# One block instead of three: stages of an eight-core attention and expert kernel joined by waits on the last users of their memory

### Which function is being tuned?

```python
x = L0_attn_hidden_states                                   # (4, 1024, 128)
x = x + 0.5 * ffn(layernorm(x), Wr, W1, b1, W2, b2)         # 8 experts, 2 of them per token
x = x + attn(layernorm(x), Wq, Wk, Wv, Wo)                  # 16 heads of 64, 4 key and value heads, causal
x = x + 0.5 * ffn(layernorm(x), Wr, W1, b1, W2, b2)

def ffn(xf, Wr, W1, b1, W2, b2):
    probs = softmax(xf @ Wr); top_v, top_i = top_k(probs, 2)
    gates = top_v / sum(top_v)
    cw = sum(gates[:, :, None] * one_hot(top_i, 8), axis=1)
    for e in range(8):
        h = relu(xf @ W1[e] + b1[e])                        # 128 -> 512
        out = out + cw[:, e:e + 1] * (h @ W2[e] + b2[e])    # 512 -> 128
    return out
```

### Which lines change?

The three blocks become one, and the three lists one list. All eight PSUM banks are taken once; the hidden products, the expert sums, the scores, the values and the items of each stage get fixed numbers among them. Where a stage is the first to write a bank that a stage before it used, PE waits on that bank's last reader. The SBUF tiles of the stages lie over each other at fixed offsets, and the second layer's tiles lie where projection weights, the first queries and a free tail lay; the first writers wait on the last users. The memset of ones for the second half of the keys and values (`set_ones`) becomes an entry of the list with waits of its own. In the list the first three hidden products of the second layer stand between the last three value products of attention; before, they stood behind the barrier. SyncE's wait-and-issue list is the old lists one behind the other.

```diff
-    def begin(self, banks):
-        self.order, self.banks, self.count = [], banks, 0
-        self.blocks.append(self.order)
+    def use(self, banks):
+        self.banks, self.count = banks, 0
...
+LAST_ITEM = 62
+LAYER_H = ((0, 1, 2), (4, 0, 3))
+LAYER_Y = ((3, 4, 5), (5, 1, 2))
+SCORE_BANKS, VALUE_BANKS = (4, 1), (2, 5)
+LAYER_ITEMS, ATTENTION_ITEMS = (6, 7), (6, 7, 0, 3)
+LAST_HIDDEN = [max(m for m in range(2 * HSTEPS) if m % H_BANKS == k) for k in range(H_BANKS)]
+LAST_SUM = [max(E for E in range(HALVES * EXPERTS) if E % Y_BANKS == k) for k in range(Y_BANKS)]
...
     def attention(self):
-        self.begin((2, 3, 4, 5))
+        self.use(ATTENTION_ITEMS)
...
+        self.do("ones", 1)
         for n in range(-1, len(STEPS)):
             if n >= 0:
                 self.do("scores", n)
+            if n == LAST_ITEM:
+                self.use(LAYER_ITEMS)
...
-        for n in range(len(STEPS) - ATT_LAG, len(STEPS)):
+        for k, n in enumerate(range(len(STEPS) - ATT_LAG, len(STEPS))):
+            self.do("hidden", 2 * HSTEPS + k)
+            self.do("lower", 2 * HSTEPS + k)
             self.do("values", n)
 
     def second_layer(self):
-        self.begin((6, 7))
...
-        for n in range(FFN_LAG[2]):
+        for n in range(ATT_LAG, FFN_LAG[2]):
             self.do("hidden", 2 * HSTEPS + n)
             self.do("lower", 2 * HSTEPS + n)
...
         def set_ones(pool, half):
 
+            if half == 1:
+                pool.wait_ge(h_used, 2 * HSTEPS)
+                pool.wait_ge(acc_done, 2 * ADDS)
...
         def pe_item(pe, x):
-            dst = now.bank[x.bank]
+            dst = bank[x.bank]
             if x.turn >= 1:
 
                 pe.wait_ge(item_free[x.bank], x.turn)
+            elif x.bank in LAYER_H[0]:
+
+                pe.wait_ge(h_lower, LAST_HIDDEN[LAYER_H[0].index(x.bank)] + 1)
+            elif x.bank in LAYER_Y[0]:
+
+                pe.wait_ge(gated_ready, LAST_SUM[LAYER_Y[0].index(x.bank)] + 1)
...
-            if m >= H_BANKS:
+            k = m - 2 * HSTEPS
+            if 0 <= k < H_BANKS:
+
+                at = LAYER_H[1][m % H_BANKS]
+                if at in SCORE_BANKS:
+                    pe.wait_ge(exp_done, len(STEPS) - 1 + SCORE_BANKS.index(at))
+                else:
+                    pe.wait_ge(item_free[at], TURNS[at])
+            elif m >= H_BANKS:
 
                 pe.wait_ge(h_lower, m - H_BANKS + 1)
...
+            if j == EXPERTS:
+
+                act.wait_ge(item_done, max(x.n for x in plan.items if x.kind in ("K", "Q", "V")) + 1)
+                act.wait_ge(s_done, LAST_STEP[1, KV_HEADS - 1] + 1)
...
-                block = first.enter_context(nc.Block())
...
-                block = second.enter_context(nc.Block())
...
-            block = third.enter_context(nc.Block())
...
+        with nc.Block() as block:
```

More of the change, by code:

```diff
@@ L1 @@
+import math
 from contextlib import ExitStack
@@ L361, in macaron_kernel @@
         raw = sb("raw", [P, 2 * RAW * FF])
+        bank = [kept.enter_context(nc.psum_tensor(f"ps{n}", [P, CHUNK], F32)) for n in range(8)]
         now.w1_raw = raw[:, 0:RAW * FF].rearrange("p (r f) -> p r f", r=RAW)
@@ L438, in gate_landed, with weights_of, hidden_bank, sum_bank @@
             return gate_in[c][e // (EXPERTS // len(gate_in[c]))], 16
+        def weights_of(c, e):
+            return now.w[c // HALVES][e]
+        def hidden_bank(m):
+            return bank[LAYER_H[m // (2 * HSTEPS)][m % H_BANKS]]
+        def sum_bank(E):
+            return bank[LAYER_Y[E // (HALVES * EXPERTS)][E % Y_BANKS]]
         def ring(m):
@@ L816, in dve_gated @@
                 dve.wait_ge(*done("lastT", c - 1))
-            nc.vector.scalar_tensor_tensor(out=now.gated[:, e % 2, 0:width], in0=now.ps_y[E % Y_BANKS][:, 0:width],
+            nc.vector.scalar_tensor_tensor(out=now.gated[c // HALVES][:, e % 2, 0:width], in0=sum_bank(E)[:, 0:width],
                                            scalar=b2[:, e:e + 1], in1=gate_of(c, e), op0=ALU.add,
@@ L1043, in pe_second @@
             if f == 0:
-                if EXPERTS * c + e >= Y_BANKS:
-                    pe.wait_ge(gated_ready, EXPERTS * c + e - Y_BANKS + 1)
+                E = EXPERTS * c + e
+                if 0 <= E - HALVES * EXPERTS < Y_BANKS:
+                    at = LAYER_Y[1][E % Y_BANKS]
+                    if at in SCORE_BANKS:
+                        pe.wait_ge(exp_done, len(STEPS) - 1 + SCORE_BANKS.index(at))
+                    else:
+                        last = SLOTS_Q * KV_HEADS - 1 + VALUE_BANKS.index(at)
+                        pe.wait_ge(out_taken, last)
+                        pe.wait_ge(sums_taken, last)
+                elif E >= Y_BANKS:
+                    pe.wait_ge(gated_ready, E - Y_BANKS + 1)
                 pe.wait_ge(w2_lower, split_of(c, e) + 1)
             pe.wait_ge(h_lower, s + 1)
[L1051 to L1054, removed]
+            fs, out, w = slice(f * P, (f + 1) * P), sum_bank(EXPERTS * c + e)[:, 0:width], weights_of(c, e)
+            h_hi, h_lo = now.h_hi[c // HALVES], now.h_lo[c // HALVES]
+            nc.tensor.matmul(out, w[2][:, fs], h_hi[:, r, 0:width], start=(f == 0), stop=False)
+            nc.tensor.matmul(out, w[2][:, fs], h_lo[:, r, 0:width], start=False, stop=False)
+            nc.tensor.matmul(out, w[3][:, fs], h_hi[:, r, 0:width], start=False,
                              stop=(f == FSL - 1)).then_inc(h_used, 1)
@@ L1062, in pe_scores @@
                 pe.wait_ge(exp_done, n - 1)
+            elif SCORE_BANKS[n] in LAYER_H[0]:
+                pe.wait_ge(h_lower, LAST_HIDDEN[LAYER_H[0].index(SCORE_BANKS[n])] + 1)
+            else:
+                pe.wait_ge(gated_ready, LAST_SUM[LAYER_Y[0].index(SCORE_BANKS[n])] + 1)
             if g == 0 and kt == 0:
@@ L1084, in pe_values @@
             u = i * KV_HEADS + g
-            out = now.ps_v[u % 2]
+            out = bank[VALUE_BANKS[u % 2]]
             if g == 0 and i in (0, 2) and kt in (0, TPC):
@@ L1093, in pe_values @@
                 pe.wait_ge(sums_taken, u - 1)
+            elif kt == 0 and VALUE_BANKS[u] in LAYER_H[0]:
+                pe.wait_ge(h_lower, LAST_HIDDEN[LAYER_H[0].index(VALUE_BANKS[u])] + 1)
+            elif kt == 0:
+                pe.wait_ge(gated_ready, LAST_SUM[LAYER_Y[0].index(VALUE_BANKS[u])] + 1)
             pe.wait_ge(exp_done, n + 1)
@@ L1368, in macaron_kernel, with overlay, take @@
-        with ExitStack() as third:
-            sb = buffers(third)
-            now.w = w_kept + [[sb(f"{w}_{e}f2", [P, FF], F32R) for w in ("w1_hi", "w1_lo", "w2_hi", "w2_lo")]
-                              for e in range(KEPT, EXPERTS)]
-            width = CHUNKS[2] * P
-            now.acc = sb("acc_f2", [P, width])
-            now.h_hi, now.h_lo = (sb(f"{n}_f2", [P, FFN_LAG[2] + 1, width], F32R) for n in ("h_hi", "h_lo"))
-            now.gated = sb("gated_f2", [P, 2, width])
-            now.bank = dict(zip((6, 7), ffn_banks(banks(third), "f2")))
-            block = third.enter_context(nc.Block())
+        def overlay(start):
+            end = start
+            def take(name, shape, dt=F32):
+                nonlocal end
+                size = (2 if dt == BF16 else 4) * math.prod(shape[1:])
+                t, end = nc.alloc_sbuf_tensor_at(name, shape, dt, offset=end), -(-(end + size) // 32) * 32
+                return t
+            return take
@@ new lines, in macaron_kernel @@
+        nq, nk = HEADS * HEAD, KV_HEADS * 2 * HEAD
+        now.wq_raw = raw[:, 0:nq]
+        now.wk_raw = raw[:, nq:nq + nk].rearrange("d (g e) -> d g e", g=KV_HEADS)
+        now.wv_raw = raw[:, nq + nk:nq + nk + KV_HEADS * HEAD]
+        own_start = -(-nc.sbuf_base // 32) * 32
+        take = overlay(own_start)
+        now.wq_hi, now.wq_lo = (take(f"wq_{x}", [P, HEADS * HEAD], F32R) for x in ("hi", "lo"))
+        now.wk_hi, now.wk_lo = (take(f"wk_{x}", [P, KV_HEADS, 2 * HEAD], F32R) for x in ("hi", "lo"))
@@ new lines, in macaron_kernel @@
+        now.wv_hi, now.wv_lo = (take(f"wv_{x}", [P, KV_HEADS * HEAD], F32R) for x in ("hi", "lo"))
+        half_start = own_start + 7 * 4 * FF
+        take = overlay(half_start)
+        now.max_rows = take("max_rows", [P, SLOTS_Q, P], F32R)[MAX_AT:MAX_AT + HEADS]
+        take = overlay(half_start)
+        now.k_low = [take("k_low0", [HEAD + 1, KV_HEADS, CHUNK], F32R)]
+        now.k_twice = [take("k_twice0", [P, KV_HEADS, CHUNK], F32R)]
+        now.v_hi = [take("v_hi0", [P, TPC, KV_HEADS, VC], F32R)]
@@ new lines, in macaron_kernel @@
+        now.v_lo = [take("v_lo0", [P, TPC, KV_HEADS, HEAD], F32R)]
+        now.neg_max = take("neg_max", [P, SLOTS_Q, HEADS])
+        now.q_both = [take("q_both0", [P, 2, HEADS, P], F32R)]
+        q_start = half_start + 4 * (2 * KV_HEADS * CHUNK + TPC * KV_HEADS * (VC + HEAD) + SLOTS_Q * HEADS)
+        layer_start = q_start + 4 * 2 * HEADS * P
+        take = overlay(layer_start)
+        now.w1_last = take("w1_last_f1", [P, RAW, FF])
```

(135 more changed lines are left out.)

255 lines of the change are left out of this document (44 added, 211 removed).

### Where does the old version spend its time?

The page is one execution under the profiler, slowest core; times in us unless marked ns, Lnnn a source line. Parts: engine busy times, 40 slices in busy tenths (PEclk is TensorE's granted clock), DMA queues, the critical chain, the costliest instruction groups (busy, mean ns, idle before and its releaser), DMA issues. The chain is left out here.

```text
span 326.8 us, 5088 instructions; the slowest of 8 cores (321.6 to 326.8 us)
## 1 busy us (share of the span) xinstructions
PE 302.1 (92%) x1638; PEld 238.1 (73%) x1638; DVE 242.1 (74%) x594; ACT 195.6 (60%) x404; POOL 145.1 (44%) x140
## 2 busy tenths in 40 slices
PE   6979998999899998789999999989999989979995
PEld 4657885788678866466687777656776669969994
DVE  3778899869788796997888887705467247987674
ACT  1625564363767323579658867799779846534551
POOL 2416567370211114604447865787656622531022
PEclk9779899999999999999799999999999999998999
DMA  5992820720203400103000300000000410000600
GB/s 122 274 291 66 216 65 11 228 69 2 67 1 99 95 0 12 53 3 65 3 0 0 67 1 2 0 2 2 0 1 2 96 36 3 0 2 4 146 0 19
DMA packets 14843, 17.36 MB, mean 53 GB/s; under 512 B 2080, under 2 KB 11488, under 8 KB 14560
## 3 DMA queue, kind: packets, MB, share of 16 engines
q1 hardware_dynamic: 13680, 16.58, 19.5%
q10 hardware_dynamic: 1136, 0.44, 0.7%
HBM read 14.56 MB, written 0.33 MB: 46 GB/s over the span
## 5 line engine op out<-in xcount | busy, mean ns | idle before, releaser
L533 ACT ACTIVATE h_hi_f<-ps_hf 128x512 fp32r<-128x512 f32 (+1 forms) x128 | 62.5, 491 | 75.9 <-PE ps_hf L921 75.7
L465 POOL TENSOR_TENSOR probs_lo<-probs,probs_hi 128x512 fp32r<-128x512 f32 (+1 forms) x69 | 80.6, 1179 | 51.9 <-ACT probs_hi L545 28.7
L797 DVE SCALAR_TENSOR_TENSOR h_lo_f<-ps_hf,h_hi_f 128x512 fp32r<-128x512 f32 (+1 forms) x128 | 69.9, 553 | 22.0 <-ACT h_hi_f L533 21.5
L544 ACT ACTIVATE probs<-ps_s 128x512 f32<-128x512 f32 x80 | 44.8, 559 | 28.0 <-PE ps_s L1078 14.3
L545 ACT ACTIVATE probs_hi<-ps_s 128x512 fp32r<-128x512 f32 x80 | 44.6, 557 | 0.0
L751 DVE CUSTOM_DVE_ANT_0 ps_i<-ps_i,mask_q 128x512 f32<-128x512 f32 x48 | 33.1, 720 | 4.5 <-PE ps_i L985 4.4
L881 POOL TENSOR_TENSOR acc_f<-acc_f,shared 128x512 f32<-128x512 f32 x10 | 13.2, 1321 | 42.9 <-DVE shared L817 42.9
L1073 PE MATMUL ps_s<-q_both,k_twice 128*128 128x512 f32 x80 | 30.8, 385 | 1.4 <-ACT probs_hi L545 1.3
L1098 PE MATMUL ps_v<-probs_hi,v_hi 128*66 128x512 f32 x80 | 31.6, 395 | 0.0
L1074 PE MATMUL ps_s<-q_max,k_low 65*128 65x512 f32 x80 | 30.1, 376 | 0.0
L1102 PE MATMUL ps_v<-probs_lo,v_hi 128*66 128x512 f32 x80 | 30.1, 376 | 0.0
(11 more groups left out here) (266 smaller groups left out, 733.2 us busy)
## 6 DMA issues: line engine op xcount, KB each, us to landing
gate_all<-gate_rows SPq DMA_DIRECT2D x8, 512.0 KB, 4.5
w_later<-in_w SPq DMA_DIRECT2D x8, 256.0 KB, 7.5
q_max<-q_both SPq DMA_DIRECT2D x4, 512.0 KB, 5.1
gate_all<-gate_rows SPq DMA_DIRECT2D x8, 256.0 KB, 5.3
raw<-in_w SPq DMA_DIRECT2D x7, 256.0 KB, 7.5
w_last_f<-in_w_last SPq DMA_DIRECT2D x7, 256.0 KB, 7.7
raw<-in_wq SPq DMA_DIRECT2D x1, 512.0 KB, 6.6
shared<-in_wo SPq DMA_DIRECT2D x1, 512.0 KB, 3.8
```

The costliest lines, as they stand in the source:

```text
L465: ops.tensor_tensor(now.probs_lo[:, n % ATT_LAG, some], now.probs[:, n % ATT_LAG, some], now.probs_hi[:, n % ATT_RING, some].bitcast(F32), ...
L533: nc.scalar.activation(now.h_hi[:, ring(m), 0:width], now.ps_h[m % H_BANKS][:, 0:width], ACT.Relu).then_inc(relu_done, 1)
L544: nc.scalar.activation(now.probs[:, n % ATT_LAG, some], now.ps_s[n % 2][:, some], ACT.Exp, scale=SCALE)
L797: nc.vector.scalar_tensor_tensor(out=now.h_lo[:, ring(m), 0:width], in0=now.ps_h[m % H_BANKS][:, 0:width], scalar=0.0, in1=now.h_hi[:, rin ...
```

### How long did it take before?

| what | value |
|---|---|
| time, median of 3 | 328.23 us (327.18 to 328.38) |
| the profiled execution's own time | 328.55 us |
| its span, the slowest core (core 7) | 326.8 us (the cores: 321.6 to 326.8) |
| mean granted clock of TensorE, cores 0 to 3 and 4 to 7 | 0.987 and 0.979 |
| PE busy | 302.1 us, 92% |
| DVE busy | 242.1 us, 74% |
| ACT busy | 195.6 us, 60% |
| POOL busy | 145.1 us, 44% |

### What did the forecast say?

TensorE, busy 92% of the span, was taken to bound the kernel, with DVE the limit behind the first seam. Gains of 0.9 + 1.3 = 2.2 us turned 328.2 into 326.0 us, range 324.6 to 327.5.

### What happened to the run time?

Faster: a run takes 1.3% less time than it did.

The changed kernel is faster, beyond the noise: 324.04 us (median of four; 321.70 to 325.08) against 327.89 us, a ratio of 0.9866 with a 95% interval of 0.9833 to 0.9900. A second timing with more rounds gave 0.9884 (0.9849 to 0.9920), 325.18 us against 328.67 us. The ratios are estimated from the fast runs and are not the quotients of these medians, which would be 0.9883 and 0.9894. The forecast was 326.0 us with a range of 324.6 to 327.5: the direction was right, the forecast gain was little more than half of the measured one.

A forecast was written before the change was run, and what follows sets the result against it.

The forecast's parts named there:

- First seam: From first expert layer into attention: PE's transposes no longer wait for DVE's last gated product, closing DVE's gap; about 0.9 us gained.
- Second seam: From attention into the second layer: early hidden products remove 1.58 us of PE gaps, some 0.25 us new waiting; about 1.3 us gained.
- the sum of 0.9 + 1.3 = 2.2 us: Both seams' gains lie on PE's or DVE's path to the end, so they add: 328.2 becomes 326.0 us.
- The feared slow case: End of attention: early relus and splits delay last copies and output moves, last norm over 3 us late; 330 us, slower 0.05.

### Why the direction was right and the size was too small

The main cause of the outcome is that the waits at the two places where blocks met are gone. With both barriers and the old order put back on the new memory places, the kernel was as slow as before (ratio 0.9990, 0.9959 to 1.0021). With the first barrier alone put back it kept a ratio of 0.9930 (0.9915 to 0.9945), and with the second barrier and the old order 0.9982 (0.9959 to 1.0006), which its time alone does not tell from no gain; the full change had 0.9866 and, timed again, 0.9884. At an equal granted clock (one slope through the spans of all cores, 2.6 us for each 0.01 of mean clock) the cores of the changed kernel were 3.35 us shorter than before, and the two parts measured by themselves sum to 3.5 us, each known to about 0.2 us.

**First seam, from the first expert layer into attention: "DVE's gap counts, about 0.9 us".** Right in mechanism, and 0.2 us too small. TensorE idled 1.12 us and DVE 0.99 us; after the change PE starts the transposes 0.23 us behind the last product, and DVE takes them with no gap. From the last product of the layer to the ninth scores product the cores without half clock (a TensorE clock of 1.2 instead of 2.4 GHz) took 25.06 us before and 23.98 us after, 1.08 us less. By size alone that lies between the two gaps. That DVE's was the one to count is shown by what follows: behind the seam DVE was busy for 3.97 of 4 us before and after, PE for 2.10 and 2.08. Counted from start to start, PE had lost 1.28 us, which is more than was gained: 1.51 us from the start of its last product, the row below, to that of the transposes at 127.01, less the usual 0.23.

```profile
125.50 0.39 PE L1054 MATMUL ps_yf<-h_hi_f,w_lo_7f 128*128 128x512 f32 x1
```

**Second seam, from attention into the second expert layer: "1.58 us of gaps less 0.25 us of new waiting, 1.3 us".** Right in mechanism, too small in size: the stretch from the last scores product to the second layer's first expert sum shrank from 8.18 to 6.59 us, a gain of 1.59 us. Both of the terms were mis-sized. The bracket in a timeline row counts PE's idle time from the modelled end of the product before. But products of 256 columns are 0.28 us long in the rows and start every 0.12 us, so they overlap by 0.16 us, and each gap costs about that more than it shows. These rows of the kernel before stand on either side of the two gaps:

```profile
264.20 0.28 PE L1102 MATMUL ps_v<-probs_lo,v_hi 128*66 128x256 f32 x1
...
266.85 0.28 PE L921 MATMUL ps_hf<-xT_lo,w_hi 128*128 128x256 f32 x1
...
267.92 1.14 PE L998 MATMUL ps_if<-ident,sums 1*128 1x1 f32 x16
```

The last value product started at 264.20 and the next product at 265.83: 1.63 us, of which 0.12 are normal, so 1.51 us were lost and not 1.35; likewise 0.39 us at the short wait of 0.23 (266.85 to 267.36). With slower first products behind each gap, PE lost 2.16 us from the last value product to the transposes of the sums (3.72 us, less four hidden products of 0.36 and the usual 0.12). By the Trainium skill, page "TensorE: Matmul & The Clock Gate", section "Step-by-step: what each phase is for", the draining of one matmul overlaps the filling of the next, so that a stream is spaced by its columns alone; the trace agrees, with 0.12 us between products that are 0.28 us long. On the other side the new wait for ACT's copy of the sums was larger than the 0.25 us forecast: 0.46 us in the row, 0.62 us by the same count (1.10 us from start to start, less 0.36 and 0.12). 2.16 less 0.62 is 1.54 us, near to the 1.59 measured. That the forecast of 1.3 came as near as it did is in part luck: its two errors, 0.58 and 0.37 us, partly cancel.

**What did the work there: the barrier or the new order?** The prediction gave them together. With the old order and no barriers the stretch took 6.82 us, and with the second barrier and the old order 8.17 us, so 1.35 us belong to the barrier and 0.23 us to the three early hidden products. Without the barrier the copies of the sums run beside hidden products in either order.

**The steps that failed: the sum of 0.9 + 1.3 = 2.2 us had both seams too small, and put everything outside them and the clock at nothing.** The seams gave 2.67 us. The rest of a core's span has three small parts. Two are 0.17 us over the attention steps and 0.13 us over the last chunk; both were still there when the blocks were put back on the new places, so they belong to the places or banks. The third is 0.27 us between the last product and the end of the span (4.39 to 4.12 us, means of the eight cores); it was gained in the kernels of one and of two blocks, and not in the one of three blocks on the new places. Together that is 3.2 us, against 3.35 at equal clock. But the device time is more than the slowest span, by 1.85 us in kernels of three blocks, by 1.94 and 2.00 us in kernels of two, and by 2.20 us in kernels of one. That gives back 0.35 us, more than the third part. Without the clock, then, about 3.0 us were to be had, so 325 us, inside the range that was given.

**What put the first timing outside the range is most likely the clock; this is argued and not shown.** The mean granted clock of the cores was 0.9888 there, 0.9866 in the second timing, and 0.9854 in the kernel before that was timed beside the second. At 2.6 us for each 0.01 this is 0.3 us of gain in the second timing and, if the kernel before ran at 0.9854 in the first one too, about 0.9 us there; the one run of it there whose clocks are on record had 0.9835. Chance alone makes differences of about half that size: the kernel before, unchanged, had 0.9870 when it was run again beside those runs at 0.9854. In part it may be the change: behind the gap at the second seam, 5 of 32 profiled cores fell to half clock in kernels with the barrier, which cost such a core 2.6 to 2.8 us, and 1 of 32 without. But behind the first seam 17 of 32 fell in kernels with the barrier and 22 of 32 without. So no effect of the change on the clock was shown beyond chance.

**The feared slow case did not come.** The relus and splits of the early hidden products were to get ahead of the last copies. From the transposes of the softmax sums to the output product the cores took 8.08 us before and 8.06 us after.

### What carries over to other kernels?

Price a barrier on TensorE by the distance from start to start across it, less the usual distance, and not by the idle time that a row shows; here that turned 1.35 us into 1.51 us, and 1.58 us of gaps into 2.16 us, the slower first products behind them included. Count on the engine that is the limit behind the barrier, as DVE was at the first seam (3.97 of 4 us busy). At the second seam most of the gain came with the barrier itself, 1.35 us; moving work of the next stage between the last steps of the one before added 0.23 us, so it is worth doing only where the list makes it cheap.

### What did the runs show of the hardware that was not expected?

- The device time beyond the slowest core's span grew as the number of blocks fell: 1.85 us for three blocks, 1.94 and 2.00 us for two, 2.20 us for one. No row shows what lies outside the span, so why stays open.
- A gap of 1.35 to 1.39 us on PE at the second seam was on 5 of 32 cores followed by about 7 us near half clock (0.53 and 0.54 in windows of 7 us), while PE was busy for over 96% of them. What PE had done before the clock fell was 4 us with 2.5 to 2.6 us busy, at full clock. The gap alone does not decide it: in the first profile of the kernel before, core 7 had 2.65 of 4 us busy around the same gap and kept full clock. And one core of the kernel without barriers in the old order fell to half clock (0.50 over 3.4 us) after 4 us with 3.49 us busy.
- Between the transposes of the sums and the output product, half clock made the stretch 2.6 to 2.8 us longer (10.7 to 10.9 against 8.1 us).
